# Norm and routing of three token groups moved into the attention before them; shared weights split at its end; expert tiles placed between 15 and 9 slots

**Profiler page.** How to read it: one execution, slowest core, us unless ns; L and a number is a source line. 1 busy time by engine, 2 the same in 40 slices (tenths; PEclk the granted TensorE clock), 3 DMA queues, 4 the chain that set the end, 5 groups by cost and what they waited for, 6 DMA issues and landing times. The chain is left out here.

```text
span 1471.7 us, 23669 instructions
## 1 busy us (share of the span) xinstructions
PE 1337.5 (91%) x8306; PEld 1172.8 (80%) x8306; DVE 868.3 (59%) x1976; ACT 771.5 (52%) x2111; POOL 458.0 (31%) x437
## 2 busy tenths in 40 slices
PE   3899999999999799999998799999999868896995
PEld 3688888888888588888887688888888757776994
DVE  4678888878876566434334445454644446554555
ACT  3577777777777243322225455656655443232551
POOL 1464554654654231000000021221112114444440
PEclk8999999999999799999999999999999978777998
DMA  6000000000004003000001300000000020012335
GB/s 235 8 1 1 8 1 0 7 0 0 0 1 92 0 1 115 1 0 0 1 1 58 132 1 1 8 0 7 0 0 1 1 59 30 29 40 80 123 113 186
DMA packets 42612, 49.45 MB, mean 34 GB/s; under 512 B 13696, under 2 KB 35145, under 8 KB 41770
## 3 DMA queue, kind: packets, MB, share of 16 engines
q1 hardware_dynamic: 38746, 38.07, 8.7%
q0 software_dynamic: 3792, 10.40, 1.9%
HBM read 35.97 MB, written 12.49 MB: 33 GB/s over the span
## 5 line engine op out<-in xcount | busy, mean ns | idle before, releaser
L802 POOL TENSOR_TENSOR probs_a<-probs_a,rden_a 128x512 f32<-128x512 f32 x128 | 133.5, 1043 | 410.2 <-DVE rden_a L763 410.2
L96 PE MATMUL bank<-wvo_hi,pc_hi_a 128*128 128x256 f32 x512 | 152.1, 297 | 3.1 <-DVE pc_lo_a L770 3.1
L97 PE MATMUL bank<-wvo_lo,pc_hi_a 128*128 128x256 f32 x512 | 144.7, 283 | 0.0
L98 PE MATMUL bank<-wvo_hi,pc_lo_a 128*128 128x256 f32 x512 | 144.6, 282 | 0.0
L1096 ACT ACTIVATE act_g_f<-bank 128x512 f32<-128x512 f32 x64 | 38.2, 597 | 189.2 <-PE bank L98 189.2
L770 DVE TENSOR_TENSOR pc_lo_a<-bank,pc_hi_a 128x512 fp32r<-128x512 f32 x128 | 87.9, 686 | 77.3 <-ACT pc_hi_a L696 77.3
L696 ACT ACTIVATE pc_hi_a<-bank 128x512 fp32r<-128x512 f32 x128 | 76.6, 598 | 99.5 <-PE bank L98 96.0
L1153 DVE TENSOR_TENSOR hid_f<-act_g_f,bank 128x512 f32<-128x512 f32 x64 | 44.0, 688 | 143.3 <-ACT act_g_f L1096 143.3
L688 ACT ACTIVATE probs_a<-bank,nbias_a,q_r_a 128x128 f32<-128x128 f32 x256 | 114.4, 475 | 21.5 <-DVE nbias_a L757 21.5
L766 DVE TENSOR_TENSOR pt_lo_a<-bank,pt_hi_a 128x512 fp32r<-128x512 f32 x128 | 87.6, 685 | 49.0 <-ACT pt_hi_a L693 49.0
L131 POOL TENSOR_TENSOR rstd<-mv,half 128x4 f32<-128x4 f32 x16 | 16.6, 1037 | 298.1 <-DVE mv L126 298.1
(11 more groups left out here) (287 smaller groups left out, 4091.4 us busy)
## 6 DMA issues: line engine op xcount, KB each, us to landing
xs_raw_f<-rows_in SPq DMA_DIRECT2D x39, 129.0 KB
q_raw_p<-in_L_xattn_Wq SPq DMA_DIRECT2D x4, 1024.0 KB, 9.4
y_tok_f<-rows_out SPq DMA_DIRECT2D x4, 1024.0 KB, 5.7
w_we_raw<-in_L_ffn_We_gate_up SPq DMA_DIRECT2D x2, 1408.0 KB, 12.5
o_raw_p<-in_L_xattn_Wo SPq DMA_DIRECT2D x1, 2048.0 KB, 10.3
x_sb<-in_x SPq DMA_DIRECT2D x4, 512.0 KB, 13.8
ctx_raw_a<-in_ctx SPq DMA_DIRECT2D x8, 256.0 KB, 2.8
o_early<-in_L_xattn_Wo SPq DMA_DIRECT2D x1, 2048.0 KB, 14.4
```

Source lines behind the costliest of these rows:

```text
L96: nc.tensor.matmul(out, w[0], x[0], start=start, stop=False)
L97: nc.tensor.matmul(out, w[0], x[1], start=False, stop=False)
L98: return nc.tensor.matmul(out, w[1], x[0], start=False, stop=stop)
L802: nc.gpsimd.tensor_tensor(probs[:, i % 2, :, :], probs[:, i % 2, :, :], scale, ALU.mult).then_inc(sem("probs_scaled"), 1)
```

**Timings so far.**

| What | us |
|---|---|
| Median of 3 runs (1463.85 to 1469.39) | 1469.05 |
| The profiled execution's own time | 1473.46 |
| Its span | 1471.7 |
| TensorE busy over the span | 1337.5 (91%) |
| TensorE busy from 1000 to 1150 us is near full; 1100 to 1150 | 48.9 of 50 |
| TensorE busy from 1150 to 1350 us (last pieces of the attention, routed block up to the tiles) | 158.3 of 200 |
| GpSimd probs by reciprocal sums (L802), one instruction | 1.04 |
| One 128x512 matmul of the first feed-forward block (L96, L97, L98 on w_gu), mean | 0.398, 0.395, 0.392 |
| Last read-back of y_tok, in the chain that ended last, from 1459.05 | 5.90 |

**Computes.**

```python
x = x + tanh(g_xattn[1]) * L1_xattn(layernorm(x), ctx, Wq, Wk, Wv, Wo)      # 16 heads of 128
x = x + tanh(g_ffn[1])   * L1_ffn(layernorm(x), ...)

def L1_ffn(x):                                   # 2048 tokens
    probs = softmax(x @ W_router.T)              # 8 experts
    rw, sel = top_k(probs, 2)
    shared = (silu(x @ Wg) * (x @ Wu)) @ Ws_down * sigmoid(x @ W_sgate.T)    # inner width 704
    gu = einsum('th,ehi->eti', x, We_gate_up)    # inner width 176
    eo = einsum('eti,eih->eth', silu(gate) * up, We_down)
    return shared + (chosen experts' rows, weighted by rw)
```

**Modification.** The router's tiles, constants and pieces become a class `Router`. For groups 0 to 2 its pieces stand in the order of the second attention, one group behind the attention; group 3 is routed on slots 0 to 7 of the routed block. The router's product is no longer split: it takes plain fp32 tokens (its own transposes, NX) and has 9 columns. The tokens are transposed a second time (X, or XF for group 0) for the shared expert's split operands. The loads of the gate and up weights start when the last query projection is done, in the space of Wq; the shared weights are split (SH) and group 0's tokens transposed (XF) in a final quad order. The output product of the last quad is cut in two (WB). The second attention's loop over groups is unrolled, since its first group differs. The tiles stand after slot 14 (AHEAD = 15), and the adding of their results on slots 18 to 23, with four y_tok buffers.

```diff
@@ quad_order, second layer
-        X0 X1 EX0 S1 Sm1 Q0 R0 Rp0 Qc0 EX1 W0 LNA0 Q1 R1 Rp1 W1 T0 S2 Th0 Tl0 W2 C0 T1 W3 S3 Sm2 Qc1 EX2 R2 Rp2
-        Th1 Tl1 Ch0 Cl0 C1 Sm3 E0 T2 E1 Ch1 Cl1 Th2 Tl2 EX3 Q2 Q3 R3 Rp3 Qc2 LNB0 Qc3 C2 Ch2 Cl2 T3 Th3 Tl3
-        S4 Sm4 C3 Ch3 Cl3 CN0"""
+        X0 X1 NX0 NX1 EX0 S1 Sm1 Q0 R0 Rp0 Qc0 EX1 W0 LNA0 NA0 RQ0 Q1 R1 Rp1 W1 T0 S2 Th0 Tl0 RT0 RQ1 W2 C0 T1 W3 S3 Sm2 Qc1 EX2 R2 Rp2
+        Th1 Tl1 Ch0 Cl0 RK0 RL0 C1 Sm3 E0 T2 E1 Ch1 Cl1 Th2 Tl2 PL0 EX3 Q2 Q3 R3 Rp3 SC0 SC1 Qc2 LNB0 NB0 RS0 Qc3 C2 Ch2 Cl2 T3 Th3 Tl3
+        S4 Sm4 C3 SC2 SC3 Ch3 Cl3 CN0"""
+def final_quad():
+    text = """
+        EX0 S1 Sm1 R0 Rp0 EX1 W0 RQ0 R1 Rp1 T0 S2 Th0 Tl0 RQ1 W1 C0 Sm2 T1 S3 Ch0 Cl0 EX2 R2 Rp2 Th1 Tl1 RK0 W2 C1 Sm3 T2
+        Ch1 Cl1 EX3 Th2 Tl2 R3 Rp3 PL0 SC0 SC1 W3 C2 T3 Ch2 Cl2 SH0 Th3 Tl3 WB0 SH1 C3 WB1 XF0 Ch3 Cl3 SH2 WB2 XF1 SC2 SC3
+        SH3 WB3 E0 SH4 SH5 E1"""
@@ attention, SyncE
                 if L == 1:
-                    load_gate_up(sp, a, [raw for raw, _ in gate_up[0]], gate_up[1])
+                    router.load(sp)
...
+                sp.wait_ge(filled["Q"], 4 * G * NQ)
                 if L == 0:
-                    sp.wait_ge(filled["Q"], 4 * G * NQ)
                     packed.load(sp)
+                else:
+                    gate_up.load(sp, a)
@@ routed block, RT
-                        for b in range(GB):
-                            for k in range(KD):
-                                last = three_pass(nc, bank[:, b * 16:(b + 1) * 16], [xt_of(p, k, m)[:, b * P:(b + 1) * P] for p in range(2)],
-                                                  [r[:, k, :] for r in router], k == 0, k == KD - 1)
+            for b in range(GB):
+                for k in range(KD):
+                    last = self.nc.tensor.matmul(bank[:, b * 16:b * 16 + NF], self.tokens[:, k, b * P:(b + 1) * P], self.weights[:, k, :],
+                                            start=k == 0, stop=k == KD - 1)
@@ GpSimd, the rows' scatter, now one piece for each sequence
+        elif name == "SC":
+            b = m * GB + i
+            pool.wait_ge(self.places_ready, m + 1)
+            for r in range(2):
+                self.scatter(self.pay[:, b, :], self.row_of[:, r, b:b + 1], self.rows_in[:, :], self.rows_sent)
@@ routed block, order
-        AHEAD = 21
+    AHEAD = 15
-            0: ["SR 0", "RT 0", "SH 2", "SH 3"],
-            1: ["RL 0", "SH 4", "SD 0"],
...
-            16: ["RK 3"],
-            17: ["TB 0"],
+        0: ["NB 3", "SD 0", "SD 1", "SE 0", "SE 1"],
+        1: ["NX 3 0", "NX 3 1", "SD 2", "SD 3", "SD 4", "SD 5", "SE 2"],
+        2: ["X 1 0", "X 1 1", "RT 3", "SE 3"],
+        3: ["RL 3"],
+        4: ["RS 3", "RQ 3 0", "SE 4", "SE 5"],
+        5: ["RQ 3 1", "SE 6", "SE 7"],
+        6: ["RK 3", "SX 0", "SX 1"],
+        7: ["PL 3", "SC 3 0", "SC 3 1", "SC 3 2", "SC 3 3", "SX 2"],
+        8: ["TB 0", "SX 3"],
+        9: ["X 2 0", "X 2 1", "SX 4"],
+        10: ["X 3 0", "X 3 1", "SX 5"],
+        11: ["SX 6"],
+        12: ["SX 7"],
+        18: ["CB 0 0"], 19: ["CB 0 1", "CB 1 0"], 20: ["CB 1 1"], 21: ["CB 2 0", "CB 2 1"], 22: ["CB 3 0"], 23: ["CB 3 1"],
-        order += steps("CB 0") + finish(G - 1) + steps("CB 1", f"E {G - 1} 0", f"E {G - 1} 1", "CB 2", "CB 3")
+    order += finish(LAST) + steps(f"E {LAST} 0", f"E {LAST} 1")
```

More of the change, by code:

```diff
@@ L101, with __init__ @@
 class TokenNorm:
-    def __init__(self, nc, core, name):
+    def __init__(self, nc, core, name, tiles=None):
         self.nc, self.core = nc, core
+        self.bn, self.mv, self.rstd = tiles or (core.bn, core.mv, core.rstd)
         self.stats_ready, self.halves_ready, self.moments_ready, self.rstd_ready = self.sems = [
@@ L110, in statistics @@
     def statistics(self, dve, m):
-        nc, bn, mv = self.nc, self.core.bn, self.core.mv
+        nc, bn, mv = self.nc, self.bn, self.mv
         for b in range(GB):
@@ L130, in root @@
         pool.wait_ge(self.moments_ready, m + 1)
-        self.nc.gpsimd.tensor_tensor(self.core.rstd[:, :], self.core.mv[:, 1, :], self.core.half[:, 0:GB], ALU.pow).then_inc(self.rstd_ready, 1)
+        self.nc.gpsimd.tensor_tensor(self.rstd[:, :], self.mv[:, 1, :], self.core.half[:, 0:GB], ALU.pow).then_inc(self.rstd_ready, 1)
     def normalise(self, dve, m, xn, ready):
@@ L136, in normalise @@
         for b in range(GB):
-            last = self.nc.vector.tensor_scalar(xn[:, b, :], flat(self.core.x[:, bass.ds(m * GB + b, 1), :]), self.core.mv[:, 0, b:b + 1],
-                                                self.core.rstd[:, b:b + 1], ALU.subtract, ALU.mult)
+            last = self.nc.vector.tensor_scalar(xn[:, b, :], flat(self.core.x[:, bass.ds(m * GB + b, 1), :]), self.mv[:, 0, b:b + 1],
+                                                self.rstd[:, b:b + 1], ALU.subtract, ALU.mult)
         last.then_inc(ready, 1)
@@ L400, in quad_order @@
         CT1 Cl3 Qp3 CN0 S4 Sm4""" if layer == 0 else """
-        X0 X1 EX0 S1 Sm1 Q0 R0 Rp0 Qc0 EX1 W0 LNA0 Q1 R1 Rp1 W1 T0 S2 Th0 Tl0 W2 C0 T1 W3 S3 Sm2 Qc1 EX2 R2 Rp2
-        Th1 Tl1 Ch0 Cl0 C1 Sm3 E0 T2 E1 Ch1 Cl1 Th2 Tl2 EX3 Q2 Q3 R3 Rp3 Qc2 LNB0 Qc3 C2 Ch2 Cl2 T3 Th3 Tl3
-        S4 Sm4 C3 Ch3 Cl3 CN0"""
-    only = {"LNA": 2, "LNB": 2, "X": 3, "CT": 2, "CN": NQ - 1, "E": NQ}
+        X0 X1 NX0 NX1 EX0 S1 Sm1 Q0 R0 Rp0 Qc0 EX1 W0 LNA0 NA0 RQ0 Q1 R1 Rp1 W1 T0 S2 Th0 Tl0 RT0 RQ1 W2 C0 T1 W3 S3 Sm2 Qc1 EX2 R2 Rp2
+        Th1 Tl1 Ch0 Cl0 RK0 RL0 C1 Sm3 E0 T2 E1 Ch1 Cl1 Th2 Tl2 PL0 EX3 Q2 Q3 R3 Rp3 SC0 SC1 Qc2 LNB0 NB0 RS0 Qc3 C2 Ch2 Cl2 T3 Th3 Tl3
+        S4 Sm4 C3 SC2 SC3 Ch3 Cl3 CN0"""
+    only = {"LNA": 2, "LNB": 2, "X": 3, "CT": 2, "CN": NQ - 1, "E": NQ, "NA": 1, "NB": 1, "NX": 2, "RT": 2, "RL": 2, "RS": 2,
+            "RQ": 3, "RK": 3, "PL": 3, "SC": 3}
     order = []
@@ L410, in quad_order @@
     return order
+def final_quad():
[3 more added lines that the diff above has]
+        SH3 WB3 E0 SH4 SH5 E1"""
+    return [(word[:-1], int(word[-1]), NQ if word[:-1] in ("SH", "XF", "WB", "E") else NQ - 1) for word in text.split()]
+ROUTE = ("SR", "NA", "NB", "NX", "RT", "RL", "RS", "RQ", "RK", "PL", "SC")
 NEXT = ("LNA", "LNB", "X", "CT", "CN")
 PROJ = ("K", "Kc", "Kq", "Kr", "KN", "KH", "KT", "KTc", "Q", "Qc", "Qv", "Qq", "Qr", "Qp", "QT", "QTc")
-RING = ("X", "CT", "K", "Q", "KT", "QT")
-DRAINED = {"Kc": "K", "Qc": "Q", "Qv": "Q", "KTc": "KT", "QTc": "QT"}
+RING = ("X", "CT", "K", "Q", "KT", "QT", "SR", "NX", "RT", "RK", "XF")
+DRAINED = {"Kc": "K", "Qc": "Q", "Qv": "Q", "KTc": "KT", "QTc": "QT", "RL": "RT", "PL": "RK"}
 def orders_of(layer):
@@ L438, in orders_of, with attention @@
     else:
-        start += each(pre, "Q", "Qc")
+        start += each(pre, "Q", "Qc") + [("SR", 0, pre)]
     start += [("S", 0, NQ), ("Sm", 0, NQ), ("CN", 0, pre)]
-    start += [s for s in quad_order(layer, NQ) if s[0] not in ("W", "E")]
+    start += [s for s in quad_order(layer, NQ) if s[0] not in ("W", "E") and s[0] not in ROUTE]
     body = [s for j in range(1, NQ + 1) for s in quad_order(layer, j)]
-    last = [s for j in range(1, NQ) for s in quad_order(layer, j)
+    last = [s for j in range(1, NQ if layer == 0 else NQ - 1) for s in quad_order(layer, j)
             if s[0] not in NEXT and not (j == NQ - 1 and s[0] in PROJ) and s[2] < NQ]
-    last += [("LNF", 0, NQ)] + each(NQ, "W") + [("E", 0, NQ), ("E", 1, NQ)]
-    return {"start": start, "body": body, "last": last}
-def attention(nc, core, layer, w, a, gate_up, norm, norm_after, packed):
+    last += [("LNF", 0, NQ)] + each(NQ, "W") + [("E", 0, NQ), ("E", 1, NQ)] if layer == 0 else final_quad()
+    return {"start": start, "plain": [s for s in body if s[0] not in ROUTE], "body": body, "last": last}
+def attention(nc, core, layer, w, a, gate_up, norm, norm_after, packed, router):
     L = layer
@@ L470, in attention @@
         pc = pair("pc", [P, 2, GB, QH, P])
-        xt = pair("xt", [P, KD, N])
+        xt = w["xt"] if L == 1 else pair("xt", [P, KD, N])
         cn = pair("cn", [P, GB, P])
@@ L512, in round_of @@
                 return g + 1
+            if name in ROUTE:
+                return max(g - 1, 0)
             if name == "E":
@@ L515, in round_of @@
             return quads(g, j)
-        per = {"X": 2, "CT": 2, "K": 4, "Q": 4, "KT": 4, "QT": 4}
-        filled = {n: sem(f"{n.lower()}_filled") for n in per}
+        per = {"X": 2, "CT": 2, "K": 4, "Q": 4, "KT": 4, "QT": 4, "NX": 2, "SR": 1, "RT": 1, "RK": 1, "XF": 2}
+        filled = {n: sem(f"{n.lower()}_filled") for n in per if n not in ROUTE and n != "XF"}
         released = {"X": sem("x_split"), "CT": sem("ct_split"), "K": sem("k_copied"), "KT": sem("kt_copied"),
@@ L527, in attention @@
             rings[part] = ring, {s: (n + shift) % 2 for n, s in enumerate(ring)}
-        assert len(rings["body"][0]) % 2 == 0 and rings["start"][0][-2:] == rings["body"][0][-2:]
+        assert len(rings["body"][0]) % 2 == 0 and rings["start"][0][-2:] == rings["body"][0][-2:] == rings["plain"][0][-2:]
+        if L == 1:
```

(122 more changed lines are left out.)

1169 lines of the change are left out of this document (584 added, 585 removed).

**Outcome.** The kernel now needs 3.3% less time.

The changed kernel took 1420.95 us, median of four runs (1419.4 to 1422.78), against 1469.22 us for the kernel before on the same chip. The ratio is 0.9668, with a 95% interval of 0.9643 to 0.9692. The change saves 48.3 us. Its profiled execution has a span of 1417.6 us, 54.1 us less than the profiled one of before. The second attention's first score product started at 829.6 us before and 826.2 us after. The four experiments started it at 829.1 to 831.1 us, so I take these 3.4 us for the spread between runs.

The account below looks back on a forecast made before the run. It took TensorE to bound the second attention, waits and a lowered clock the routed block. Idle time 28, end 11, clock 8 and work 8, less 10 friction, gave 45 us: 1469 to 1424 us, 1402 to 1446 in 8 of 10.

Parts of the forecast that it names:

- The wait for the sorted rows: Before the tiles in the routed block: TensorE's 8.2 us wait is removed, since six slots will cover the scatters.
- the idle time ahead of the tiles: Routed block: 28 us go: 8.2 for sorted rows, 11 for normalised tokens and split weights, some 10 of other waits.
- The end would shrink by 11 us: After the tiles: read-back (5.9 us) and adding of groups 2 and 3 leave the tail, 22 to about 11 us.
- The clock would give 8 us: Shared-expert matmuls in the routed block: fewer holes bring 8 us of at most 20, over 240 matmuls.
- Less work of TensorE: Router: 96 matmuls, 31 us, become 32 unsplit, 10 to 16 us; 32 more transposes add 9; net about 8.
- some 20 us into the attention: Second attention: three groups' share of routing work, some 20 us, stands there unhidden, already counted in the balance.
- 10 us of friction: Second attention: 10 us charged for DVE's chained routing operations and GpSimd's two scatters a sequence ahead of the probs scaling.
- The wait for split weights: Routed block: the 7.6 us wait for the first split weights goes in part; with normalised tokens' 6.5, 11 us counted.
- The forecast way to a slower kernel: Twelve attention quads stall 5 us each, late load lowers the clock: 60 and 10 lost, about 1484 us; slower 0.05.

**Why the prediction came out right, and where its terms were off.**

The main cause: the routing of three token groups was moved from the slots, where its pieces brought TensorE waits and a lower clock, into the attention, where they fitted between other work. With the tiles in their old place, the routing in the attention took 1433.09 us and on the slots 1455.64 us, 22.5 us for this move alone. With the routing on the slots TensorE was idle for 27.6 us of the stretch from slot 0 to the tiles, against 9.9 us without it.

The other parts: placing the tiles after 15 slots and not 21 saves 12.1 us (1433.09 to 1420.95 us). With routing and split undone and the tiles late, the rest of the rewriting still saves 14.5 us (1469.92 to 1455.43 us); which part of it does so was not tried. The split of the shared weights in the attention's end, with the transposes of group 0 for the shared expert, is worth up to 9.3 us once the routing is gone from the slots and the tiles are early (1430.2 against 1420.95 us; some 1.5 us of it are that experiment's own order) and nothing clear before (1455.43 against 1455.64 us). So the parts don't add up in every order.

The forecast was 1424 us, faster; 1420.95 us was measured. Term by term, in the two profiled executions:

- The wait for the sorted rows, 8.2 us, would be covered: right. It isn't among the waits after, and it came back (6.5 us) in the kernel with the routing on the slots.
- Of the idle time ahead of the tiles 28 us would go: too large. TensorE's idle time from slot 0 to the tiles fell from 29.5 to 10.3 us, by 19 us, and in the gap ahead of slot 0 from 5.8 to 5.2. What stays are waits for the low half of the hidden values, 7.1 us (5.6 before), and the gap between the blocks, 5.2 us.
- The end would shrink by 11 us: right. From the first addition of expert rows in the last chain to the end went from 19.9 to 8.9 us, TensorE's idle time behind the tiles fell by 10.9 us (from 17.0 to 6.1), and putting the tiles back cost 12.1 us.
- The clock would give 8 us on the shared expert's products: close. 81 of 288 512-column products ran at 1.2 GHz before and 32 after, 0.42 against 0.23 us from start to start, which makes 10 us.
- Less work of TensorE would give a net 8 us (31 us of router products become 10 to 16 us, and 9 us of transposes come on top): the net came out, for another reason. Count times mean is not time here, as records overlap: the router products of the kernel before took 16.7 us from the first start to the next work, not 31, and took 7.3 us after. The transposes of tokens took 6.5 us for 32 and 6.8 us for 64. The net is 9 us, but little of it is less work. At the starts of the higher clock (0.11 us apart) the 96 products would have taken 10.6 us, and at the attention's 1.7 us a group the unsplit ones 6.8 us; 32 more transposes at the attention's 0.79 us for eight take 3.2 us. That leaves an estimated 0.6 us for the work, and some 8 us for the clock at which it ran. Of the routing's work the forecast put some 20 us into the attention; the pieces measured 12.7 us there.
- The move would cost 10 us of friction in the attention beyond the work: too large. With 12.6 us more of busy time, TensorE's idle time there rose by 2.5 us against the kernel before, and by 4.8 us between the kernels with the routing on the slots and in the attention. The mechanism named is there, but small: TensorE's waits for the probs that GpSimd scales went from 4.1 to 5.9 us. GpSimd's 0.98 us scatters and VectorE's chained operations found room beside a TensorE that was busy 95% of the stretch.
- The wait for split weights, 7.6 us, would go in part: it went, but not by the moves priced. It is a wait for the down weights (w_ds_lo), and it is absent too in the kernel with routing, tiles and gate and up split undone. That kernel splits the down weights on slots 0 and 1, where the kernel before has them on slots 1 to 5, and stays 14.5 us below the kernel before; the place of this split was not tried alone. These 14.5 us are not all on top of the terms above: this wait and 20 of the 49 faster 512-column products (4 us) are in them.

So the total was right in part by luck. The forecast had 29 us less idle time (28 + 11 - 10) and 28.2 us were measured, since the idle term ahead of the tiles was 8 us too large and the friction 7.5 us too large. It had 16 us less busy time (8 + 8) and 22.5 us were measured: the 512-column products gave some 10 us, the router products and transposes 9, and the tiles, which the forecast left as they were, 3.0 us (88.2 to 85.3 busy). The forecast way to a slower kernel, stalls of 5 us in twelve quads, didn't occur.

**What to carry to other kernels.**

Move a chain of small dependent operations out of the stretch where TensorE already waits, into one where it is busy and the other engines have time free (VectorE and ScalarE were busy 56% and 58% of the attention after): here the same routing cost TensorE's timeline 17 us in the attention and 40 us on the slots. Price a matmul by the distance from start to start in the timeline, at the clock of the stretch where it will run, not by its length times the count: 96 router products had lengths that sum to 31 us and took 16.7. Put work whose result comes back through memory so that enough other work follows it: nine slots hid the read-back and 28 of the 32 additions, and with three slots the kernel took 12 us more.

**What the runs showed of the hardware that was not expected.**

- The eight 9-column fp32 router products of a group left 16 records, two for each. In the attention, at a granted clock of 1.00, the 16 took 1.71 us to the next work (from 963.92), 0.11 us each; one 16-column product of the split form also took 0.11 us from start to start at the higher clock. So a plain fp32 product of few columns took 0.21 us and the three passes of the split form 0.33 us. On the slots after, at a granted clock of 0.83, the same 16 records took 2.15 us.
- The gap between two blocks of the program was not constant: 5.2 us after, 4.7 us with the tiles late, 3.1 us with the routing on the slots. In the first two GpSimd's last scatters run into it (1.7 and 1.1 us of GpSimd time within the gap). The next block's first work started 2.9 us after the end of the last scatter (1191.8 to 1194.75) and 3.1 us with the tiles late (1196.5 to 1199.6), and 2.8 us in the kernel with the split put back (1194.9 to 1197.7), though VectorE had ended 2.4, 1.8 and 4.8 us before it. Without scatters there, with the routing on the slots, it started 0.3 us after VectorE's end (1178.9 to 1179.2). So the scatters at the attention's end seem to hold the gap open by about 2 us; no run moved them alone.
